# A graph layer on one core: ScalarE makes the distances of a pair of edge tiles one pair ahead of its one-hot rows

### What does this kernel compute?

```python
    a = exp_e / jnp.maximum(denom[dst], 1e-16)
    msg = feat_v[src] * a[:, :, None]
    rst = jax.ops.segment_sum(msg, dst, num_segments=N)
...
    xn = _layernorm(x, axis=-1)
    x = x + _L0_gnn_ref(xn, src, dst, ...) + _L0_mix_ref(xn[None], ...)[0]
    x = x + _L0_ffn_ref(_layernorm(x, axis=-1)[None], ...)[0]
```

### What was edited?

The two buffers of distances become a ring of eight (four pairs), picked by `(u + c) % 4`. ScalarE writes the two distances of pair `u + 1` ahead of the two one-hots of pair `u`. The one-hots of the last pair of a block follow the loop. At a border the node numbers move, then only the distances of the border pair are made for the next block; its one-hots for that block come in that block's own part, which is behind `copy_sums` of the block just ended and `deviation2`. The copy of the transposed rows (`copy_xn2`) moves behind those distances. The row of zeros that opens the PSUM sums becomes 160 elements long to make room.

```diff
--- before.py
+++ after.py
@@ -276,10 +276,11 @@
         candv, cfl, last_max, spare = wk(3784, 2 * NCH), wk(3816, 2), wk(3820, NB), wk(5500, TB * P)
 
         onehot = [wk(2112 + 128 * s, P) for s in range(2)]
-        absd = [wk(2368 + 128 * s, P) for s in range(2)]
+
+        absd = work[0:P, 2912:2912 + 8 * P].rearrange("p (s n) -> p s n", n=P)
         iota_f = wk(2624, P)
         one125 = wk(2750, 1)
-        zrow = wk(2752, D)
+        zrow = wk(2752, 160)
         thr = wk(3266, 1)
         cmp = wk(3272, ET // 2)
         cnt = wk(3674, 2)
@@ -1086,14 +1087,18 @@
             act.wait_ge(S["iota_ready"], 1)
             act.wait_ge(S["hi_ready"], 1)
 
+            def distances(u, c):
+                for s in range(2):
+                    d_ = absd[:, bass.ds(2 * ((u + c) % 4) + s, 1), :].rearrange("p a n -> p (a n)")
+                    fn(d_, iota_f[0:P, :], ACT.Abs, bias=negdst[:, bass.ds(2 * u + s, 1)]).then_inc(S["act_step"], 1)
+
             def onehots(u, c):
-
                 for s in range(2):
                     k2 = 2 * (u + c) + s
-                    fn(absd[s][0:P, :], iota_f[0:P, :], ACT.Abs, bias=negdst[:, bass.ds(2 * u + s, 1)]).then_inc(S["act_step"], 1)
+                    d_ = absd[:, bass.ds(2 * ((u + c) % 4) + s, 1), :].rearrange("p a n -> p (a n)")
                     act.wait_ge(S["act_step"], k2 + c + 1)
                     act.wait_ge(S["onehot_free"], k2 + 1)
-                    fn(onehot[s][0:P, :], absd[s][0:P, :], ACT.Relu, scale=-1.0, bias=1.0).then_inc(S["onehot_ready"], 1)
+                    fn(onehot[s][0:P, :], d_, ACT.Relu, scale=-1.0, bias=1.0).then_inc(S["onehot_ready"], 1)
 
             def copy_xn2(t):
                 act.wait_ge(S["xn2_transposed"], t + 1)
@@ -1102,16 +1107,18 @@
 
             def block_onehots(c, lo, hi):
                 with act.If(lo < hi):
+
                     with act.Fori(lo, hi) as u:
-                        onehots(u + 1, c)
-
-                if not isinstance(c, int) or c >= 4:
-                    copy_xn2(c - 4)
-
+                        distances(u + 1, c)
+                        onehots(u, c)
+
+                onehots(hi, c)
                 fn(iota_f[0:P, :], iota_f[0:P, :], ACT.Identity, bias=one125[0:P, :]).then_inc(S["act_step"], 1)
                 act.wait_ge(S["act_step"], 2 * (hi + c) + 2 + c + 1)
                 if not isinstance(c, int) or c < T - 1:
-                    onehots(hi, c + 1)
+                    distances(hi, c + 1)
+                if not isinstance(c, int) or c >= 4:
+                    copy_xn2(c - 4)
 
             def copy_sums(c, hi):
                 act.wait_ge(S["onehot_free"], 2 * (hi + c) + 2 + 2)
@@ -1129,7 +1136,7 @@
                 fn(stds[0:P, bass.ds(t % 2, 1)], stat[:, bass.ds(t, 1), 1:2].rearrange("p a n -> p (a n)"), ACT.Sqrt, bias=eps[0:P, :])\
                     .then_inc(S["std_ready"], 1)
 
-            onehots(0, 0)
+            distances(0, 0)
             def last_xn2(c):
 
                 if isinstance(c, int) and c >= T - 4:
```

### What did one profiled run look like?

The page is one execution under the profiler, slowest core; times in us unless marked ns, Lnnn a source line. Parts: engine busy times, 40 slices in busy tenths (PEclk is TensorE's granted clock), DMA queues, the critical chain, the costliest instruction groups (busy, mean ns, idle before and its releaser), DMA issues.

```text
span 3220.7 us, 47573 instructions
## 1 busy us (share of the span) xinstructions
PE 2582.4 (80%) x10455; PEld 1771.1 (55%) x10456; DVE 1624.0 (50%) x2925; ACT 993.5 (31%) x2564; POOL 2237.3 (69%) x1846
## 2 busy tenths in 40 slices
PE   4749999999999978883588777777887888934998
PEld 2437766677667744442355555555665666723443
DVE  5702222222222248879854555566666667667332
ACT  1302222222222210002355444455555555600111
POOL 7277777777777777787777877777777777400454
PEclk9979999999999999896699999999999999956999
DMA  5341111111111133331566666777777777530111
GB/s 152 115 110 32 29 29 30 31 29 29 29 32 35 23 81 98 100 97 30 150 172 172 175 179 180 182 189 189 192 195 195 194 197 194 139 111 0 43 52 38
DMA packets 276650, 342.28 MB, mean 106 GB/s; under 512 B 164903, under 2 KB 184078, under 8 KB 276468
## 3 DMA queue, kind: packets, MB, share of 16 engines
q0 software_dynamic: 218592, 227.11, 31.3%
q1 hardware_dynamic: 52189, 97.76, 9.3%
q10 hardware_dynamic: 5812, 16.77, 1.5%
HBM read 286.69 MB, written 55.25 MB: 106 GB/s over the span
## 4 chain that ended last, share of the span: by engine, by line
PE 57%; DMA 13%; issue 11%; DVE 10%; POOL 4%; ACTq 1%; ACT 1%; DVEq 1%; another core or an unknown queue 1%; SPq 1%; POOLq 0%
PE ps L633 55%; DMA R<-val_tab,src_i 5%; DMA work<-in_x_dram 5%; POOL R L587 4%; DMA xm_tab<-work 2%; DMA tb<-tb 1%; DVE work L1322 1%; PE ps L920 1%; DVE work L1532 1%; DVE R L1387 0%; DVE R L1419 0%; PE ps L878 0%; DVE R L1438 0%; ACT work L1096 0%
## 5 line engine op out<-in xcount | busy, mean ns | idle before, releaser
L633 PE MATMUL ps<-R,work 125*125 (+3 forms) x5240 | 1681.1, 472 | 255.3 <-issue 84.0
L633 PEld LDWEIGHTS ps<-R,work 125*125 125x125 f32 (+2 forms) x5240 | 977.3, 195 | 864.8 <-issue 745.0
L545 POOL DMA_INDIRECT R<-el_tab,src_i x800 | 1005.6, 1257 | 332.8 <-issue 332.8
L587 POOL DMA_INDIRECT R<-val_tab,src_i x800 | 987.4, 1234 | 280.0 <-issue 193.2
L1438 DVE TENSOR_TENSOR R<-R,ps (+1 forms) x800 | 523.1, 693 | 153.7 <-DVE ps L1427 78.1
L1096 ACT ACTIVATE work<-work 125x125 f32<-125x125 f32 x900 | 277.8, 309 | 517.5 <-PE ps L633 341.6
L633 PE MATMUL ps<-work,R 128*128 128x250 f32 x1600 | 358.5, 382 | 49.2 <-DVE work L1262 49.2
L1093 ACT ACTIVATE work<-work,negdst 125x125 f32<-125x125 f32 x900 | 353.5, 393 | 57.5 <-issue 29.5
L633 PEld LDWEIGHTS ps<-work,R 128*128 128x128 f32 x1600 | 308.2, 194 | 86.1 <-issue 49.2
L1274 DVE TENSOR_TENSOR R<-ps,R 125x512 f32<-125x512 f32 x50 | 34.6, 692 | 353.5 <-PE ps L633 353.5
L611 POOL DMA_INDIRECT R<-out_dram,work x56 | 55.9, 998 | 218.4 <-DVEq L1605 201.7
(11 more groups left out here) (251 smaller groups left out, 2158.5 us busy)
## 6 DMA issues: line engine op xcount, KB each, us to landing
work<-in_x_dram SPq DMA_DIRECT2D x50, 500.0 KB
R<-el_tab,src_i POOLq DMA_INDIRECT x800
R<-val_tab,src_i POOLq DMA_INDIRECT x800
val_tab<-R SPq DMA_DIRECT2D x50, 253.9 KB
work<-R SPq DMA_DIRECT2D x25, 500.0 KB
xm_tab<-work ACTq DMA_DIRECT2D x25, 500.0 KB
work<-xm_tab SPq DMA_DIRECT2D x50, 250.0 KB
out_dram<-R SPq DMA_DIRECT2D x50, 250.0 KB
```

The source lines that it names most:

```text
L545: eng.indirect_dma_start(out=ELP[:, g, c, :], out_offset=None, in_=el_tab[:, :], in_offset=bass.IndirectOffsetOnAxis(ap=src_i[:, t:t + 1], ...
L587: eng.indirect_dma_start(out=ring[:, slot, :], out_offset=None, in_=val_tab[:, :], in_offset=bass.IndirectOffsetOnAxis(ap=src_i[:, 2 * u + ...
L633: return pe.matmul(o, l, r, start=start, stop=stop)
```

### How fast was the old version?

| | before |
|---|---|
| time, median of 3 | 3231.05 us (3228.25 to 3237.27) |
| profiled execution, its time and span | 3222.5 us, 3220.7 us |
| busy share of the span: PE, DVE, ACT, POOL | 80%, 50%, 31%, 69% |
| one-hots L1096, first to last start | 1577.6 to 2822.1 us |
| gathers L587, first to last start | 1530.2 to 2784.3 us |
| L1093 (distance) mean of one, x900 | 393 ns |
| L1096 (one-hot) mean of one, x900 | 309 ns |

### What happened to the run time?

Change in run time: +1.3%.

| | before | after |
|---|---|---|
| time, median | 3228.09 us (3227.48 to 3237.27) | 3271.76 us (3265.28 to 3276.27) |
| ratio | | 1.0127, 95% interval 1.0111 to 1.0144 |
| one-hot matmuls, first to last start | 1240 us | 1298 us |
| gathers of value rows, first to last start | 1254 us | 1304 us |

The changed kernel is slower by 44 us. (TensorE takes 898 tiles in both, 449 pairs, one pair less than is told above; the kernel before made one-hots for a last pair that nobody reads.) The profiled execution of it took 3282 us, ten more than its median, so the difference of the two traces (59 us of span) is larger than that of the medians.

What follows compares the result with a forecast made beforehand. TensorE and GpSimd were taken to share the bound in the stage's last third, GpSimd alone earlier. About +27 us of border against up to 15 us of gain gave +12 us: 3243 us, between 3210 and 3280.

Steps and rivals of the forecast that it cites:

- TensorE and GpSimd share the bound: Last third of the one-hot matmul stage: GpSimd stands 28.4 us for TensorE, so both bound it; earlier GpSimd alone.
- The wait of a one-hot for its distance is mostly hidden, so the gain is at most 15 us: Inside blocks: the 0.39 us distance is mostly made while TensorE works, so removing its wait gains at most 15 us.
- The border: 1.6 us at each, 80 us in all: Between blocks: first one-hots wait for the copy of the sums, 3.2 us, about half covered; 1.6 us left, 50 blocks.
- The sum, +27 us of border against up to 15 us of gain: Whole kernel: border loss after absorption by gathered tiles and GpSimd's slack, less the distance gain, makes +12 us.
- The strongest other side, ScalarE's pace for a pair: If ScalarE's pace makes TensorE idle, back-to-back one-hots bring TensorE to its own speed: about 3205 us; faster given 0.28.

### Why the prediction had the direction right and the size wrong

The kernel became slower by 44 us (ratio 1.0127, 1.0111 to 1.0144). The main cause is the ring of distance buffers: to find the buffer, ScalarE's sequencer works out an index between TensorE's release of a one-hot buffer and the one-hot, at each of 898 tiles. With the changed border and distances still one pair ahead, but in two fixed buffers, the ratio was 1.0028 (1.0011 to 1.0045), so 0.99% of 1.27% is gone without the ring. The ring alone in the kernel before gave a ratio of 1.0061 (1.0036 to 1.0086), 18 us. So the ring's share lies between about a half and three quarters of the loss; the fixed buffers also changed the order of distances and one-hots inside a pair, and that was not priced apart.

- *TensorE and GpSimd share the bound.* Right. GpSimd's gathers took 1304 us from first to last start instead of 1254, and its wait for TensorE's ring slots rose from 57.5 to 119.3 us. GpSimd's busy time with gathers stayed (987 and 983 us); that of TensorE in the stage rose from 1007 to 1070 us for the same 4234 matmuls, in part by the lower clock.
- *The wait of a one-hot for its distance is mostly hidden, so the gain is at most 15 us.* Right as far as it goes: the one-hot is released by TensorE and not by its distance (341.6 us of ScalarE's idle time ahead of one-hots ended by TensorE before, 22.1 by the distance). After, the wait for the distance is 2.9 us, and no gain of it can be seen.
- *The border: 1.6 us at each, 80 us in all.* Right in size. From the last one-hot matmul of a block to the first of the next, the last 45 borders took 109.2 us before and 174.6 after: 1.45 us more at each. Most of it did not reach the end. With the border as changed and fixed buffers (where the growth was 0.8 us at each) the kernel lost 9 us by the ratio. Two things fit that: GpSimd's ring of gathered rows was not yet full in the early blocks, and before the change TensorE lost time on the next tiles as well. From the last matmul of a block to the fifth tile of the next, the growth is only 10.8 us over the 36 borders where ScalarE's outer loop does not turn (297.7 to 308.5 us), 0.3 us each, and 12.4 us over the nine others (98.5 to 110.9).
- *The sum, +27 us of border against up to 15 us of gain.* This is the step that failed: it had no term for the ring inside a block. Register work was priced only at the border. For the two terms that it had, its +12 us is close to what the changed kernel lost without the ring, 9 us by the ratio and 13 by the medians; as neither term was measured by itself, that may be luck. The missing term measured 18 us with the ring alone and 32 us as what went with the ring (by the ratios). In the trace of the change the one-hot starts 0.14 to 0.19 us behind TensorE's release, before 0.02 us. As two one-hot buffers alternate, release, one-hot, matmul is a chain, and TensorE's closest pairs of tiles, 1.75 us apart before, are 1.85 us apart after and 1.75 us again with fixed buffers. The first block, which has no border in it, grew from 146.6 to 167.0 us, 0.18 us for each of its 116 tiles, and the same with the ring alone (167.3). That this is about the delay of a release is no proof: the median pair of tiles there went from 2.49 to 3.02 us, to the time of two of GpSimd's gathers, where its two delays together make some 0.3 us. That TensorE was short of one-hots could be read: its tile started within 0.34 us of the end of its one-hot at 285 of 898 tiles before, and at 597 after.
- *The strongest other side, ScalarE's pace for a pair.* That ScalarE's pace limits TensorE did not hold. The closest 2% of its pairs were 1.69 us apart before, already less than the 1.75 us that TensorE needs for a pair. Two one-hots back to back did come closer (0.29 us from start to start at the closest 2%, 0.71 before), but the first of a pair came at the closest 2% 1.02 us behind the second of the last, against 0.79, with two distances and the index work between. TensorE got no more pairs for it: in the changed kernel the closest pairs of both engines are 1.85 us apart.
- *The two delays share one reserve.* Ring alone 0.61%, order and border alone 0.28%, both 1.27%. The ring of gathered rows was full again from the 21st block in the changed kernel, from the 37th before; what one delay used up the other no longer finds. This reading fits the backlog, but no run varied the ring of gathered rows, and the order inside a pair could make up the difference as well.

The Trainium skill, "Perfetto Trace Analysis", section "Sequencer Loop", says that an engine instruction goes into a queue where it waits for its semaphores, while a control instruction is executed by the sequencer itself. By that, register work that follows a wait of the sequencer itself starts only when that wait is over; the trace agrees, with 898 register instructions on the line of the one-hot after (median 75 ns) and none before, and with one-hots 0.14 to 0.19 us behind the release and not 0.02 us. In the kernel before, with the ring and a spare semaphore step, working out the index once more behind the waits took 3384.73 us and taking it over from ahead of them 3323.07 us, on one chip. That kernel makes each one-hot right behind its distance, so these 62 us hold the delay behind the distance, too.

The clock took a part. From the first to the last one-hot matmul it was granted at 1.2 GHz for 163 us instead of 129. At a late border (first the timeline, then the stretch around it with its granted clock, 0.51, behind the busy times) TensorE stood 1.99 us for the first one-hot, and the 40 matmuls that followed began at half the clock, 0.43 us apart until 2605 us and 0.22 us behind it:

```profile
2602.38 11.32 PE L634 MATMUL ps<-R,work 125*125 x40 [1.99 <-ACT work L1101]
```

```profile
2602.00:2604.00 2.00, 1.62 (x4) 1.32 (x5) 1.54 (x5) 1.15 (x4) 0.10 (x1) 0.51 0.35 125
```

The Trainium skill, "TensorE: Matmul & The Clock Gate", section "HAM oscillation — how this bites in real kernels", describes this: waits between bursts of matmuls bring the clock down, and the next burst starts slow. The trace agrees at this border. It isn't the cause, as the ring alone had only 75 us at the lower clock and was slower than before all the same.

What stays open: how the ring's delay of 0.1 to 0.2 us at each tile becomes its 18 to 32 us, and the border's own share, since putting back one of its two moves made the kernel slower (3327.93 us with only the one-hots ahead of the copy of the sums, as the copy for the gates then waited behind them; 3287.62 us with only the copy for the gates back), and in both kernels that had the one-hots back (with both moves back 3268.24 us) ScalarE stood 6.5 to 11.3 us at each of eight turns of its outer loop, some 70 us in sum, which covered it.

### What carries over to other kernels?

Between a release and the instruction that it releases, no address should be left to work out: look at what the sequencer does on that line, as 0.1 to 0.2 us there can count at every tile when two buffers alternate between two engines. A ring that removes a wait which the trace shows to be short must be priced with its index, at every trip of the loop and not only where the order changes. A reserve (here gathered rows) can hide the first delay and so make two small ones look harmless when taken alone.

### What did the runs show of the hardware that was not expected?

- TensorE's steps on the semaphore that frees a one-hot buffer come bunched against GpSimd's gathers: of 594 recorded steps between 1600 and 2690 us before, 63% fell 0.5 to 0.6 or 1.2 to 1.4 us behind the start of a gather (the gather's instruction takes 1.21 us, the next starts 1.52 us behind it), where about 21% of the tiles' last matmuls started; after, 72% of 615. Some 12% of the steps before and 15% after came more than 1 us behind the last matmul recorded ahead of them. The first block fits that: with the ring its median pair of tiles took 3.02 us, two gathers, and 2.49 us before. So a hand-over between TensorE and ScalarE may wait on something of the gather, and a small delay may cost more than itself. That is a coincidence in time; no run took the gathers away.
- A step on a semaphore that nobody reads, once per tile between wait and one-hot, cost 0.69% (0.43 to 0.95), with the one-hot 0.11 us behind the release instead of 0.02. The two are not told apart.
